# The seam between a dense product and the first graph step: buffers, banks and order of the last two tiles

## The diff under test

`xT` is doubled and used in turn. The input products go to banks 4 and 7 in turn, those of tile 9 to bank 3. TensorE turns tile 9 ahead of tile 8's input products, and its loop over tiles is written out, as is ScalarE's. VectorE does the first four parts of the graph step between the input work of tiles 8 and 9; ScalarE makes two high states ahead of the step's first tanh where it made five. GpSimd adds the first eight tiles, and the last two behind parts 1 and 5.

```diff
-AHEAD = 5
+AHEAD = 2
+INPUT_AT = {1: 8, 5: 9}
-        xT = tiles(o_tail, KD, TN, 128)
+        xT = [tiles(o_tail + b * D, KD, TN, 128) for b in range(2)]
+        def input_bank(t):
+            return 3 if t == NT - 1 else (4, 7)[t % 2]
# GpSimd
-            with pool.Fori(0, NT) as t:
+            with pool.Fori(0, NT - len(INPUT_AT)) as t:
+                add_input(t)
...
+            for p in range(PARTS):
+                low_part(0, p)
+                if p in INPUT_AT:
+                    add_input(INPUT_AT[p])
# VectorE
             for t in range(2, NT):
                 integer_tile(t)
-                graph_input(t - 2)
+                input_state(t - 2)
+                input_dots(t - 2)
...
-            for t in range(GROUND):
-                low_state(0, t)
-            graph_input(NT - 2)
             for p in range(GROUND):
+                low_state(0, p)
                 matrix_part(0, p)
-            graph_input(NT - 1)
+            input_state(NT - 2)
+            matrix_part(0, GROUND)
+            input_dots(NT - 2)
+            matrix_part(0, GROUND + 1)
+            input_state(NT - 1)
+            low_state(0, GROUND)
+            low_state(0, GROUND + 1)
+            input_dots(NT - 1)
             for k in range(STEPS):
-                for p in range(0 if k else GROUND, PARTS):
+                for p in range(0 if k else GROUND + 2, PARTS):
# ScalarE
-            def x_copy(t, first=False):
+            def x_copy(t):
                 for half in range(2):
-                    if not first:
-                        act.wait_ge(g0_mm, t)
+                    if t >= 2:
+                        act.wait_ge(g0_mm, t - 1)
                     act.wait_ge(turned, 2 * NT + 2 * t + half + 1)
-                    act.activation(xT[:, 4 * half:4 * half + 4, :],
+                    act.activation(xT[t % 2][:, 4 * half:4 * half + 4, :],
...
                     if p >= 2 or not first:
                         act.wait_ge(m_set, k * PARTS + p - 2 + 1)
+                    else:
+                        act.wait_ge(g0_out, NT - 2)
# TensorE
-            def graph_input(t, first=False):
+            def graph_input(t):
                 pe.wait_ge(turned_out, 2 * NT + 2 * t + 2)
-                if not first:
-                    pe.wait_ge(g0_out, t)
+                if t >= 2:
+                    pe.wait_ge(g0_out, t - 1)
                 for k in range(KD):
-                    last = pe.matmul(bank(4), xT[:, k, :], w1[:, k, :], start=(k == 0), stop=(k == KD - 1))
+                    last = pe.matmul(bank(input_bank(t)), xT[t % 2][:, k, :], w1[:, k, :],
+                                     start=(k == 0), stop=(k == KD - 1))
...
-            with pe.Fori(3, NT) as t:
+            for t in range(3, NT):
                 integer_product(t)
                 graph_input(t - 2)
                 turn_x(t - 1)
...
             target_row(0, 0)
+            turn_x(NT - 1)
             graph_input(NT - 2)
-            turn_x(NT - 1)
             graph_input(NT - 1)
...
                     if s == 0 and (k or t >= ACCS):
                         pe.wait_ge(g_out, bank_free(k, t))
+                    elif s == 0 and t == ACCS - 1:
+                        pe.wait_ge(g0_out, NT)
```

More of the change, by code:

```diff
@@ L496, in _, with add_input @@
                     add_bias(STAGED + k)
-            with pool.Fori(0, NT) as t:
+            def add_input(t):
                 pool.wait_ge(g0_out, t + 1)
@@ L516, in add_state @@
                 pool.tensor_tensor(X[:, t, H:D], X[:, t, H:D], state[:, t, :], ALU.add).then_inc(x3_ready, 1)
-            with pool.Fori(0, STEPS - 1) as k:
+            for p in range(PARTS):
+                low_part(0, p)
+                if p in INPUT_AT:
+                    add_input(INPUT_AT[p])
+            with pool.Fori(1, STEPS - 1) as k:
                 for p in range(PARTS):
@@ L790, in integer_tile, with input_state @@
                 normalise(y[1], X[:, t, :])
-            def graph_input(t):
+            def input_state(t):
                 if t == 0:
@@ L797, in graph_input, with input_dots @@
                 dve.wait_ge(g0_mm, t + 1)
-                dve.tensor_tensor(state[:, t, :], bank(4), b1_row, ALU.add).then_inc(g0_out, 1)
+                dve.tensor_tensor(state[:, t, :], bank(input_bank(t)), b1_row, ALU.add).then_inc(g0_out, 1)
+            def input_dots(t):
                 dve.wait_ge(g0_out, t + 1)
@@ L1104, in _ @@
             root(2 * NT + 1)
-            x_copy(0, first=True)
-            with act.Fori(1, NT - 1) as t:
+            x_copy(0)
+            for t in range(1, NT - 1):
                 root(t + 2 * NT + 1)
@@ L1419, in _ @@
             integer_product(2)
-            graph_input(0, first=True)
+            graph_input(0)
             turn_x(1)
-            with pe.Fori(3, NT) as t:
+            for t in range(3, NT):
                 integer_product(t)
```

## The computation

```python
# x is 1250 x 1024; src and dst hold 20000 edges
x = x + L0_gnn(layernorm(x), edges, ...)
x = x + L0_ffn(layernorm(x)[None], rhs)[0]      # rows and columns rounded to int8, integer product
x = x + L1_gnn(layernorm(x), W1, b1, Wg, bg, src, dst)
x = x + L1_ffn(layernorm(x)[None], ...)[0]

# L1_gnn:
x1 = feat @ W1 + b1                              # 1250 x 512: the graph's input
gnn = x1
for k in range(4):
    alpha = tanh(gnn[col] @ Wi + gnn[row] @ Wj + bg[k])
    agg = segment_sum(norm[:, None] * alpha * gnn[row], col)
    gnn = gnn + agg
return concatenate([x1, gnn], axis=1)
```

## The kernel as it stood

| what | value |
|---|---|
| median time | 1213.23 us |
| profiled execution: its time, its span | 1214.15 us, 1212.4 us |
| TensorE busy, share of the span | 1144.7 us, 94% |
| VectorE, ScalarE, GpSimd busy | 723.4, 530.8, 421.3 us |
| TensorE busy from 502 to 526 us, granted clock | 18.92 of 24.00 us, 0.86 |
| TensorE busy from 526 to 555 us, granted clock | 25.46 of 29.00 us, 0.88 |
| TensorE busy from 555 to 590 us, granted clock | 35.00 of 35.00 us, 1.00 |
| ScalarE's two copies of turned tile 9 (L1098) | 511.27 to 512.34 us |
| VectorE's last `state` (L798), GpSimd's last add (L501) | 525.30, 526.20 us |
| GpSimd's first low half (L506) | 527.80 us |

### Profiler output for the unedited kernel

The page is one execution under the profiler, slowest core; times in us unless marked ns, Lnnn a source line. Parts: engine busy times, 40 slices in busy tenths (PEclk is TensorE's granted clock), DMA queues, the critical chain, the costliest instruction groups (busy, mean ns, idle before and its releaser), DMA issues.

```text
span 1212.4 us, 16972 instructions
## 1 busy us (share of the span) xinstructions
PE 1144.7 (94%) x5732; PEld 867.8 (72%) x5732; DVE 723.4 (60%) x1457; ACT 530.8 (44%) x1026; POOL 421.3 (35%) x394
## 2 busy tenths in 40 slices
PE   4999999999989899889999999996999999999997
PEld 3666556555444455458778777775899999999997
DVE  7888778665377777675585774836542356542222
ACT  8866666420066401244553454535543325443310
POOL 2133333563442011153444353563233332333331
PEclk9999999999999999979999999997899999999999
DMA  8100100333231200010000000010022221221225
GB/s 228 51 2 1 34 9 28 86 103 85 68 103 52 96 0 0 17 52 1 1 18 1 1 1 1 3 33 1 35 77 81 69 70 52 70 87 70 70 96 161
DMA packets 20514, 61.07 MB, mean 50 GB/s; under 512 B 2580, under 2 KB 6229, under 8 KB 20445
## 3 DMA queue, kind: packets, MB, share of 16 engines
q1 hardware_dynamic: 20445, 60.18, 16.3%
HBM read 55.06 MB, written 5.12 MB: 50 GB/s over the span
## 4 chain that ended last, share of the span: by engine, by line
PE 59%; issue 22%; POOL 9%; DVE 6%; ACT 3%; POOLq 0%; SPq 0%; DMA 0%; DVEq 0%; ACTq 0%
PE ps L1503 14%; PE ps L1475 9%; PE ps L1358 7%; PE ps L1403 6%; POOL m_lo L506 6%; PE ps L1292 5%; PE ps L1276 4%; PE ps L1381 3%; PE ps L1304 3%; PE ps L1311 3%; POOL w_lo L511 2%; PE ps L1394 2%; PE ps L1278 1%; DVE arena_high L559 1%; PE ps L1265 1%
## 5 line engine op out<-in xcount | busy, mean ns | idle before, releaser
L1503 PE MATMUL ps<-x_hi,w_hi 128*128 128x314 f32 (+1 forms) x768 | 240.9, 314 | 7.6 <-DVE x_lo L908 7.4
L1503 PE MATMUL ps<-x_hi,w_lo 128*128 128x314 f32 (+1 forms) x768 | 237.7, 310 | 0.0
L1503 PE MATMUL ps<-x_lo,w_hi 128*128 128x314 f32 (+1 forms) x768 | 237.5, 309 | 0.0
L511 POOL TENSOR_TENSOR w_lo<-w_raw,w_hi 128x1024 fp32r<-128x1024 f32 x48 | 115.0, 2396 | 242.3 <-ACT w_hi L1117 242.3
L506 POOL TENSOR_TENSOR m_lo<-m_scratch,m_hi 125x500 fp32r<-125x500 f32 (+1 forms) x120 | 131.9, 1108 | 154.9 <-ACT m_hi L1126 154.9
L1475 PE MATMUL ps<-g_hi,m_hi 125*125 125x512 f32 x400 | 161.2, 403 | 11.6 <-POOL m_lo L506 11.6
L1475 PE MATMUL ps<-g_lo,m_hi 125*125 125x512 f32 x400 | 159.7, 399 | 0.0
L1475 PE MATMUL ps<-g_hi,m_lo 125*125 125x512 f32 x400 | 159.3, 398 | 0.0
L1503 PEld LDWEIGHTS ps<-x_hi,w_hi 128*128 128x128 f32 x768 | 146.6, 191 | 10.8 <-DVE x_lo L908 5.5
L1503 PEld LDWEIGHTS ps<-x_lo,w_hi 128*128 128x128 f32 x768 | 147.3, 192 | 0.0
L1503 PEld LDWEIGHTS ps<-x_hi,w_lo 128*128 128x128 f32 x768 | 147.0, 191 | 0.0
(11 more groups left out here) (156 smaller groups left out, 1821.5 us busy)
## 6 DMA issues: line engine op xcount, KB each, us to landing
w_raw<-in_W_ffn SPq DMA_DIRECT2D x48, 512.0 KB, 3.5
arena_high<-in_x SPq DMA_DIRECT2D x10, 448.0 KB
arena_high<-in_rhs SPq DMA_DIRECT2D x8, 512.0 KB, 4.0
arena_low<-in_rhs SPq DMA_DIRECT2D x8, 512.0 KB, 3.8
arena_low<-in_x SPq DMA_DIRECT2D x1, 2240.0 KB
arena_low<-in_x SPq DMA_DIRECT2D x5, 448.0 KB
out_x<-arena_low SPq DMA_DIRECT2D x1, 2240.0 KB
arena_low<-in_W SPq DMA_DIRECT2D x1, 2048.0 KB, 8.4
```

Of the source, the lines that this page charges most:

```text
L511: pool.tensor_tensor(w_lo[b][:], w_raw[b][:], w_hi[b][:].bitcast(F32), ALU.subtract).then_inc(w_lo_set, 1)
L1503: last = pe.matmul(bank(2 * b + g, cn, 128), lhs[b][:, w], rhs_s[operand][:, k, c0:c0 + cn], start=(k == 0 and j == 0), stop=(k == KD - 1 ...
```

## On the chip

The edit saved 1.2% of the run time.

The changed kernel takes 1200.11 us, median of four runs (1199.91 to 1203.14), where the kernel before takes 1213.31 us in the same comparison (four runs, 1213.18 to 1215.73): a ratio of 0.9879, 95% interval 0.9859 to 0.9899. That is 13.2 us less.

The account below looks back on a forecast made before the run. TensorE's idle and half-speed time at the seam was taken as removable: the first twelve graph products end near 520.5, not 534.81, saving 14.3 us, less 0.4 for small seams. Forecast 1199.3 us, range 1196.5 to 1203.5.

Parts of the forecast that it names:

- The second wait: Ahead of the first graph products: TensorE idles 4.28 us because GpSimd's first low part queues behind the last add.
- The first wait: Between tile 8's and tile 9's products: tile 9's copies, turned late, leave TensorE idle for 3.55 us.
- Buffers in the stretch ahead: From 435 to 502 us TensorE is always busy, so a second buffer and more banks are priced at nothing.
- Supply of later parts: In the graph step: later parts arrive about every 2 us against 2.80 us of products, so supply should hold.
- the strongest way to the other side: First group: late parts, ten sources at half clock, 24.8 us lost against 14.3 gained, 1223.7 us; slower had chance 0.03.

## Looking back

### Why the prediction was right in its time and wrong in two steps

The main cause: at the seam between the last input products and the first graph products TensorE stood idle twice, 3.55 and 4.28 us (and 0.80 us ahead of that), and ran at half speed for a while behind each of the two. The change removes all of it. From the first row of targets to the thirteenth graph product the kernel took 33.01 us before and 18.55 us after: 8.51 us less idle time and 5.95 us less busy time for the same 62 records of matmuls, with the granted clock going from 0.79 to 1.00. The whole kernel went from 1213.31 to 1200.11 us.

- **The time: 1199.3 us forecast, 1200.11 us measured.** The sum, from the end points of the seam, gave 14.3 us, less 0.4 for small seams; the traced seam gave 14.46 us. It rested on one execution: in a second trace of the kernel before, the same two waits cost less clock, the seam was 30.73 us, and the change would be worth 12.19 us there. The measured 13.2 us lies between the two. The same idle waits stood in both traces, so the spread is that of the half-speed work; how long that lasted in the timed executions, which have no trace, stays open. So the close hit is partly luck: the forecast was read from the dearer of the two traces. What lies behind the seam only shifted, as forecast: 677.59 us in the first trace before and 677.15 in the first after.
- **The second wait, GpSimd's first low half behind its last add: right.** With all ten adds put ahead of the low halves again, and nothing else changed, an idle time of 4.21 us came back and the seam grew from 18.55 to 24.34 us.
- **The first wait: its size right, its cause half right, and the banks wrongly put at nothing.** The prediction said that the second buffer and the banks were worth nothing, and that the copies of tile 9, turned late, left TensorE idle for 3.55 us. What TensorE waited for last was the bank. The kernel before had told so, in its timeline of all engines:

```profile
511.27 1.07 ACT L1098 ACTIVATE arena_low<-ps 128x500 f32<-128x500 f32 x2 [7.11 <-PE ps L1265]
512.22 3.16 ACT L1134 ACTIVATE g_hi<-state,dis_c 125x512 fp32r<-125x512 f32 x5
512.98 1.42 DVE L824 SCALAR_TENSOR_TENSOR g_lo<-state,dis_c,g_hi 125x512 fp32r<-125x512 f32 x2 [6.04 <-ACT g_hi L1134]
514.31 0.69 DVE L798 TENSOR_TENSOR state<-ps,arena_high 125x512 f32<-125x512 f32 x1
```

  The copies (L1098) end at 512.34, and 2.80 us later, at 515.14, the products start, when VectorE has emptied the one bank (L798). VectorE had been idle for 6.04 us, but its queue had two low states (L824, the low halves of the graph's input) first, which wait for ScalarE's high states (L1134), which wait in ScalarE's queue behind the copies of tile 9. With buffers and banks alone the idle time was 0.79 us, and the seam took 25.57 us, 7.44 less than in the first trace and 5.16 less than in the second. So the banks are not worth nothing. But the late turning is the root of the chain: with everything changed but the turning, VectorE wrote tile 8's `state` only at 517.39 us, over 3 us behind the copies, and that did TensorE no harm (0.79 us of idle time, a seam of 19.48 us) as tile 9 had its own bank. With everything changed but the banks, VectorE wrote it at once, and the seam took 19.64 us with 0.87 us of idle time. So either the bank or the early turning removes the first wait but for 0.8 to 0.9 us, and with the one in place the other is worth about 1 us (0.93 and 1.09). The early turning with one bank and the engines' old orders was not run. It also needs the second buffer: in the kernel before, ScalarE copies tile 9 only when tile 8's products are done with `xT`. No run here has one buffer, so what the buffer alone is worth stays open.
- **Buffers in the stretch ahead: right.** In the integer and input products ahead of the seam TensorE was busy 67.00 of 67.00 us before and after, so a buffer had no wait to remove there.
- **Supply of later parts: its outcome right, its rate wrong.** The prediction said that later parts arrive about every 2 us. The fourth low half was done at 521.14 us and the fifth at 527.90, 6.76 us behind it, because VectorE had tile 9's `state` (from 521.09), two low states and the dot products ahead of that part. That is the delay which the prediction named as the strongest way to the other side. VectorE multiplied that part only at 524.91 us. It cost nothing, as four parts were done by 521.14: TensorE comes to the fifth source near 532.1 us (four sources of about 2.8 us each from 520.9 us), over 4 us behind its low half, and had no wait in the first group. So the loss from waits at half clock did not come.

The Trainium skill, "TensorE: Matmul & The Clock Gate", section "Why this matters for your kernels", advises against long idle gaps of TensorE between bursts because the clock falls to its lower level. The traces agree: behind 3.55 us of idle time sixteen products took 10.12 us, behind 0.79 us they took 7.13 us.

The Trainium skill, "PSUM — Partial Sum Buffer", section "Summary: rules for kernel authors", tells authors to let matmuls go to another bank than the one that is being read. The run with buffers and banks alone agrees for the order before (3.55 us of idle time became 0.79), and the run with one bank shows how little it is worth when the reader comes at once: 0.87 us.

### What to carry to other kernels

When a wait ends on another engine's short instruction, look at what stood ahead of that instruction in its own queue, and follow it back to its root: here one 0.69 us write held TensorE up 2.80 us longer than the copies that it also needed, because the write was queued behind work that waited, over ScalarE, for those same copies. Two changes that remove the same wait do not add up, so price each with the other absent and with it present. Count a wait of TensorE with the half-speed work behind it, and take that second part from more than one trace.

### What the runs showed of the hardware

The cost in clock of the same wait is not constant. In two executions of the kernel before, idle times of 3.55 and 3.54 us were followed by sixteen records of input products of 10.12 and 8.68 us, against 7.0 to 7.1 us at full clock. In four executions a wait of 4.21 to 4.28 us stood ahead of the first graph products, and the twelve of them took 5.28 and 4.45 us (the kernel before), 4.44 us (buffers and banks alone) and 4.18 us (all adds first); without a wait ahead of them they took 3.15 to 3.19 us. The trace that the prediction was read from has the dearest of each. The integer product at about 408 us, 3.62 us long in the first trace of before, took 4.98 us in the second. The seams of the two traces of before differ by 2.28 us from such work alone, with the kernel unchanged, though both spans are 1212.4 us.
